# Three permuting products become transpositions, and every engine gets a new order

## The edit

The three products of block 9 become transpositions by the identity, the constants `spread` and `gather` go, and the features are permuted by the access patterns of two VectorE instructions: the copy that spreads the values over the heads' slots, and the residual's product with the gate, whose form changes from scalar-tensor-tensor to tensor-tensor. Apart from this the scheduler's model is changed: it knows more of when VectorE and GpSimd hold each other up (`port_from_on`, `PORT_EARLY`, `freed_before_end`), which modelled costs differ a little, and the step `gb` may start a block earlier. The table `NUDGE` is replaced by another, so that the order of the steps on all engines, the banks and the engines chosen for some steps are new for the whole kernel.

```diff
-TABLE_LOAD = 1.283
-PORT_SWITCH = 0.04
+TABLE_LOAD = 1.42
+PORT_EARLY = {DVE: 0.17, POOL: 0.09}
...
 NUDGE = {
...
-        add(POOL, "gb", 0.424, (DVE, "sum", L3_SELF - 1, s), (DVE, "G", L3_SELF, 0))
+        add(POOL, "gb", 0.424, (DVE, "sum", L3_SELF - 2, s), (DVE, "G", L3_SELF, 0))
...
-            add(PE, "RS", 0.223, (DVE, "factors"), fills=("RS",))
+            add(PE, "RS", 0.109, (DVE, "factors"), fills=("RS",))
...
-            add(PE, "V", 0.223, (DVE, "T"), fills=("V",))
+            add(PE, "V", 0.109, (DVE, "T"), fills=("V",))
...
-        add(ACTE, f"exp{g}", 1.26, (DVE, f"max{g}"))
-        add(DVE, f"rcp{g}", 0.084, (ACTE, f"exp{g}"), empties=f"S{g}")
+        add(ACTE, f"exp{g}", 1.278, (DVE, f"max{g}"))
+        add(DVE, f"rcp{g}", 0.09, (ACTE, f"exp{g}"), empties=f"S{g}")
...
-def waits_for_port(key):
-
-    return key[0] == DVE and (key[1] in ("norm", "squares", "factors", "heads", "keys")
-                             or key[1] == "sum" and key[2] >= L3_SELF) or key[1][:4] == "prob" or key[1] in (*SUMS, "xb")
+def port_from_on(key):
+
+    _, step, b, _ = key
+    if step == "norm" and b == 0 or step == "sum" and b >= L3_SELF:
+        return 0.21, 0.0
+    if step in ("norm", "heads") or step[:4] == "prob":
+        return 0.0, 0.0
+    return (0.0, 0.13) if step in ("squares", "factors", "keys", "xb", *SUMS) else None
+
+
+def freed_before_end(key):
+
+    return {"power": 0.12, "inverse": 0.6}.get(key[1], 0.0)
...
-        if port[key] and e == DVE and pool_from <= start - 0.06 < pool_to:
-            start = pool_to + PORT_SWITCH
+        if e == DVE and port[key] and pool_from < start + port[key][0] < pool_to - PORT_EARLY[DVE]:
+            start = pool_to - PORT_EARLY[DVE] - port[key][0] + port[key][1]
+        elif e == POOL and port_from <= start < port_to - PORT_EARLY[POOL]:
+            start = port_to - PORT_EARLY[POOL]
...
-                    mm(bank(u, 0, N), hsq[p], c("ident"), start=True, stop=True).then_inc(done[PE], 1)
+                    nc.tensor.transpose(bank(u, 0, N), hsq[p], c("ident")).then_inc(done[PE], 1)
...
-                        mm(bank(u, 0, D), hT[p][:, :], c("spread"), start=True, stop=True).then_inc(done[PE], 1)
+                        nc.tensor.transpose(bank(u, 0, D), hT[p][:, :], c("ident")).then_inc(done[PE], 1)
...
-                    wt = c("gather") if b == L3_SELF else weights({3: "proj1", 4: "out1", 10: "out3"}[b])
...
+                    if b == L3_SELF:
+                        nc.tensor.transpose(bank(u, 0, D), hT[p][:, :], c("ident")).then_inc(done[PE], 1)
...
+                if b == L3_SELF:
+                    tt(of_head(xn[p][:, :]), bank(u, 0, D).rearrange("p (j r e) -> p r j e", r=T4, e=HD),
+                       of_head(gates[p][:, 0:D]), ALU.mult).then_inc(vector_part, 1)
...
-                    nc.vector.tensor_copy(own_features[p], bank(u, at, at + D).rearrange("p (j r e) -> p r j e", r=T4, e=HD))\
+                    stored = "p (r j e) -> p r j e" if b == L3_SELF else "p (j r e) -> p r j e"
+                    nc.vector.tensor_copy(own_features[p], bank(u, at, at + D).rearrange(stored, r=T4, e=HD))\
```

More of the change, by code:

```diff
@@ L34 @@
 for _n, _w in [("ident", 128), ("neghalf", 1), ("cos", 128), ("sin", 128), ("negsin", 128), ("center", 128),
-               ("mean8", H), ("spread", 128), ("gather", 128), ("rowmask", 4)]:
+               ("mean8", H), ("rowmask", 4)]:
     CONST[_n] = slice(_c, _c + _w)
@@ L375, in steps_of @@
         add(DVE, "PV", 0.24, (PE, "MX1"), empties="PV")
-        add(PE, "PJ", 0.223, (DVE, "PV"), fills=("PJ",))
+        add(PE, "PJ", 0.109 if b == L3_SELF else 0.223, (DVE, "PV"), fills=("PJ",))
         add(DVE, "sum", 0.2 if b < L3_SELF else 0.525, (PE, "PJ"), total, empties="PJ")
@@ L415, in is_transpose @@
 def is_transpose(key):
-    return key[1] in ("T", "CT") or key[1][:2] == "PT"
+    return key[1] in ("T", "CT") or key[1][:2] == "PT" or key[2] == L3_SELF and key[1] in ("RS", "V", "PJ")
 def wait_of(key, engine):
@@ L531, in schedule @@
     table_for = {key: table_of(key) for key in cost}
-    port = {key: waits_for_port(key) for key in cost}
+    port = {key: port_from_on(key) for key in cost}
     ahead = {key: AHEAD.get(KIND[key[2]]) if key[0] == PE and key[1][0] == "S" else None for key in cost}
@@ L541, in schedule @@
     end, bank_of, table, array = {}, {}, "exp", "whole"
-    pool_from = pool_to = 0.0
+    pool_from = pool_to = port_from = port_to = 0.0
     turned = []
@@ L608, in schedule @@
                     best = (score, key, start, open_[:n], e, waits)
-            if best is not None and (choice is None or best[2] < choice[2]):
-                choice = best
-        _, key, start, banks, e, waits = choice
+            if best is not None:
+                best += (best[2] + (port[best[1]][0] if e == DVE and port[best[1]] else 0.0),)
+                if choice is None or best[-1] < choice[-1]:
+                    choice = best
+        _, key, start, banks, e, waits, _ = choice
         for taker in cost_on[key]:
@@ L623, in schedule @@
         if e == POOL:
-            pool_from, pool_to = start, free[e]
+            pool_from, pool_to = start, free[e] - freed_before_end(key)
+        elif e == DVE and port[key]:
+            port_from, port_to = start + port[key][0], free[e]
         if turning[key]:
@@ L1160, in step_of @@
                         pe.wait_ge(done[by], count)
-                    wt = c("gather") if b == L3_SELF else weights({3: "proj1", 4: "out1", 10: "out3"}[b])
                     vacated()
-                    mm(bank(u, 0, D), hT[p][:, :], wt[:, :],
-                       start=True, stop=True).then_inc(done[PE], 1)
+                    if b == L3_SELF:
+                        nc.tensor.transpose(bank(u, 0, D), hT[p][:, :], c("ident")).then_inc(done[PE], 1)
+                    else:
+                        mm(bank(u, 0, D), hT[p][:, :], weights({3: "proj1", 4: "out1", 10: "out3"}[b])[:, :],
+                           start=True, stop=True).then_inc(done[PE], 1)
             set_up()
@@ L1410, in residual_sum @@
                 i = b - L3_SELF
+                of_head = lambda t: t.rearrange("p (r j e) -> p r j e", r=T4, e=HD)
                 if fresh(dve, gates_loaded[p], 16 * (s // STREAMS + 1)):
                     dve.wait_ge(gates_loaded[p], 16 * (s // STREAMS + 1))
-                stt(out=xn[p][:, :], in0=bank(u, 0, D), scalar=0.5 if b == L3_FF else 1.0,
-                    in1=gates[p][:, i * D:(i + 1) * D], op0=ALU.mult, op1=ALU.mult).then_inc(vector_part, 1)
+                if b == L3_SELF:
+                    tt(of_head(xn[p][:, :]), bank(u, 0, D).rearrange("p (j r e) -> p r j e", r=T4, e=HD),
+                       of_head(gates[p][:, 0:D]), ALU.mult).then_inc(vector_part, 1)
+                else:
+                    stt(out=xn[p][:, :], in0=bank(u, 0, D), scalar=0.5 if b == L3_FF else 1.0,
+                        in1=gates[p][:, i * D:(i + 1) * D], op0=ALU.mult, op1=ALU.mult).then_inc(vector_part, 1)
                 parts[0] += 1
@@ L1717, in constants @@
     t[:, CONST["center"]] = np.eye(128) - np.repeat(mean8, HD, axis=1)
-    spread = np.eye(128)[:, OUT_FEATURE]
-    t[:, CONST["spread"]], t[:, CONST["gather"]] = spread, spread.T
     member = (p[:, None] // HD) % T4 == np.arange(T4)[None, :]
```

## What the kernel has to compute

```python
h = modulate(ln(x), shift_sa, scale_sa)
q = ln(_heads(h, H)) * qn_w + qn_b          # H = 16 heads of 8 features
k = ln(_heads(h, H)) * kn_w + kn_b
v = _heads(h, H)
attn = jax.nn.softmax(jnp.einsum('bhqd,bhkd->bhqk', q, k) * scale, axis=-1)
h = _unheads(jnp.einsum('bhqk,bhkd->bhqd', attn, v))
x = x + gate_sa[:, None, :] * h
```

## The kernel as it stood

| what | value |
|---|---|
| median of 3 executions | 1442.89 us (1442.88 to 1444.26) |
| profiled execution | 1445.14 us, span 1443.3 us |
| TensorE matmul, busy | 1382.3 us, 96% |
| VectorE, busy | 1295.3 us, 90% |
| ScalarE, busy | 1093.2 us, 76% |
| GpSimd, busy | 899.8 us, 62% |
| mean granted TensorE clock | 0.994 |

### One profiled run, no edit

How to read it: one execution, slowest core, us unless ns; L and a number is a source line. 1 busy time by engine, 2 the same in 40 slices (tenths; PEclk the granted TensorE clock), 3 DMA queues, 4 the chain that set the end, 5 groups by cost and what they waited for, 6 DMA issues and landing times.

```text
span 1443.3 us, 40587 instructions
## 1 busy us (share of the span) xinstructions
PE 1382.3 (96%) x15146; PEld 1162.5 (81%) x15146; DVE 1295.3 (90%) x3547; ACT 1093.2 (76%) x4945; POOL 899.8 (62%) x1017
## 2 busy tenths in 40 slices
PE   6999999999989999999999999999999999999987
PEld 5888878888876888888788887778787888878865
DVE  7898999987999998898998999998989998988898
ACT  1668888866877888788885876757888977886766
POOL 4667667644776676556566575785776654665564
PEclk9999999999999999999999999999999999999999
DMA  9400000000000000000000000000000000000000
GB/s 295 134 2 2 2 2 7 2 2 17 9 2 8 14 2 2 2 7 2 7 2 22 9 3 20 6 4 8 2 2 2 2 2 9 11 2 7 13 7 7
DMA packets 17557, 23.81 MB, mean 16 GB/s; under 512 B 4672, under 2 KB 13904, under 8 KB 17360
## 3 DMA queue, kind: packets, MB, share of 16 engines
q1 hardware_dynamic: 15664, 17.49, 4.0%
q10 hardware_dynamic: 1696, 3.72, 0.7%
HBM read 20.13 MB, written 1.07 MB: 15 GB/s over the span
## 4 chain that ended last, share of the span: by engine, by line
PE 59%; DVE 27%; ACT 8%; POOL 4%; issue 1%; ACTq 0%; DMA 0%; SPq 0%; DVEq 0%
PE ps L978 11%; PE ps L1102 10%; DVE negmax L1499 6%; PE ps L1143 6%; PE ps L1129 6%; PE ps L994 5%; ACT E L1192 5%; PE ps L1065 3%; PE ps L1004 3%; PE ps L1092 3%; PE ps L1116 3%; PE ps L1079 3%; PE ps L1154 2%; DVE E L1664 2%; POOL E L1333 2%; DVE E L1567 2%
## 5 line engine op out<-in xcount | busy, mean ns | idle before, releaser
L1192 ACT ACTIVATE E<-ps,negmax 128x128 f32<-128x128 f32 x2048 | 678.4, 494 | 63.7 <-DVE negmax L1499 62.8
L1340 POOL TENSOR_TENSOR E<-E,rinv 128x512 f32<-128x512 f32 x482 | 501.1, 1050 | 280.4 <-DVE rinv L1508 278.9
L1192 ACT ACTIVATION_READ_ACCUMULATOR E<-ps,negmax 128x1 f32 x2048 | 555.5, 304 | 0.0
L1499 DVE TENSOR_REDUCE negmax<-ps 128x4 f32<-128x512 f32 x512 | 326.8, 680 | 29.7 <-PE ps L1065 14.7
L1102 PE MATMUL ps<-consts,E 128*128 128x128 f32 x2048 | 287.0, 277 | 10.7 <-POOL E L1340 7.1
L1102 PEld LDWEIGHTS ps<-consts,E 128*128 128x128 f32 x2048 | 229.9, 142 | 60.4 <-POOL E L1340 30.8
L1230 ACT ACTIVATE E<-ps 128x512 f32<-128x512 f32 x262 | 164.7, 655 | 97.9 <-PE ps L1102 96.9
L1333 POOL TENSOR_TENSOR E<-E,prod 128x512 f32<-128x512 f32 x124 | 160.9, 1308 | 40.3 <-DVE prod L1570 35.1
L1664 DVE COPY E<-ps 128x512 f32<-128x512 f32 x250 | 167.0, 679 | 7.7 <-PE ps L1102 6.6
L1279 POOL TENSOR_TENSOR rstd<-ve,consts 128x1 f32<-128x1 f32 (+1 forms) x192 | 111.8, 584 | 57.6 <-DVE ve L1452 55.9
L1129 PE MATMUL ps<-E,VV 128*64 128x128 f32 x2048 | 130.6, 277 | 1.4 <-ACT E L1230 0.9
(11 more groups left out here) (155 smaller groups left out, 2720.4 us busy)
## 6 DMA issues: line engine op xcount, KB each, us to landing
VV<-all_gates SPq DMA_DIRECT2D x16, 192.0 KB, 3.0
w_f<-res_f SPq DMA_DIRECT2D x6, 256.0 KB, 9.8
w_cq<-res_cq SPq DMA_DIRECT2D x2, 512.0 KB, 9.9
w_co<-res_co SPq DMA_DIRECT2D x2, 512.0 KB, 13.2
w_f<-res_f SPq DMA_DIRECT2D x2, 512.0 KB, 8.4
out_x<-X SPq DMA_DIRECT2D x16, 64.0 KB, 1.5
E<-in_x SPq DMA_DIRECT2D x15, 64.0 KB, 1.9
w_ck<-res_ck SPq DMA_DIRECT2D x2, 384.0 KB, 11.1
```

The source lines that it names most:

```text
L1192: last = nc.scalar.activation(E[p][:, h, :], bank(u, j * N, (j + 1) * N), ACT.Exp, bias=negmax[p][:, h:h + 1], accum_out=bank(u, j * N, j ...
L1340: tt(e, e, rinv[p][:, T4 * g:T4 * g + T4].unsqueeze(2).broadcast_to([N, T4, N]), ALU.mult).then_inc(done[POOL], 1)
L1499: nc.vector.tensor_reduce(negmax[p][:, T4 * g:T4 * g + T4], bank(u).rearrange("p (h m) -> p h m", h=T4), AX, ALU.max, negate=True).then_in ...
```

## Forecast, written ahead of the run

The prediction took TensorE, busy for 1382.3 of 1443.3 us, to bound the kernel. From 1442.9 us it took 5 for shorter products and 7 for a better order, giving about 1431 us, range 1417 to 1444.

## On the chip

The edit cost 1.2% of the run time.

The changed kernel takes 1462.32 us (median of four, 1461.57 to 1463.6) against 1443.58 us for the kernel before, measured in the same rounds: a ratio of 1.0125 with a 95% interval of 1.0105 to 1.0145. It is slower by about 1.3%, where the prediction had it faster.

What follows compares the result with a forecast made beforehand.

Steps and rivals of the forecast that it cites:

- That TensorE sets the time, with 61 us of idleness to win: Whole kernel: TensorE busy 1382.3 of 1443.3 us, so a better order can win at most about 61 us of idleness.
- That an order with GpSimd's work in mind wins back some of it, 7 us: Order of all engines: placing held-up VectorE instructions with GpSimd's work in mind wins 7 us, with wide uncertainty.
- That 4 to 6 us of TensorE's shorter work reach the end: Last narrow self-attention: 48 products made transpositions save 6.9 us of TensorE, 59% to 90% of it on the path.
- That the permuting costs VectorE nothing: VectorE instructions that now permute keep their sizes, the residual's product only loses a scalar; nothing counted.
- The strongest way to the other side: Order tuned to waits the chip lacks, TensorE idle 15 us more: 1453 us; slower by over 0.2% had chance 0.13.

## Afterwards

### Why the prediction was wrong

The forecast was about 1431 us (range 1417 to 1444): some 5 us less from three shorter TensorE products and 7 us less from a better order. The kernel took 1462.32 us.

**The main cause.** One edit in the scheduler's rules let the step `gb`, the product of a gate with a bias row on GpSimd, start right after the residual sum of block 7 and not after that of block 8. The transfer that brings this gate is issued after the same sum, and the scheduler knows nothing of it. So GpSimd stood idle for 61.6 us ahead of these 16 steps in the changed kernel, some 45 us of it behind transfers that take 3.0 us (median) to land and 16 us for sums that came late, and with it stood whatever came next in its row: reciprocal roots that the normalisation needs, probabilities that TensorE transposes. With these 16 steps moved eight places back in GpSimd's row, and nothing else changed, the kernel took 1433.73 us, 0.9912 of the kernel before, where the changed kernel took 1462.32 us, 1.0125 of it. So the early place costs 1.0125 / 0.9912 = 1.0215, some 27 us by the profiled spans to 31 us by the ratios, and the rest of the change is a gain of 0.9%. The kernel before with `gb` moved to the earlier place took 1509.17 us, 4.3% longer than without.

**That TensorE sets the time, with 61 us of idleness to win: it held as far as it was tested.** TensorE has 59% of the chain that ended last in the kernel before and 63% to 66% in the changed kernel and in those with `gb` later. The changed kernel has 11.3 us more idleness than the kernel before and 5.2 us more busy time; with `gb` later it has 53.4 us of idleness, 7.6 less than before. What the forecast left out is that TensorE's busy time moves too, for the same instructions, with the granted clock.

**That an order with GpSimd's work in mind wins back some of it, 7 us: this step failed for the kernel as it was changed.** In place of 7 us less idleness there were 11.3 us more. What was missed is that the same edit of the model removed a delay that had covered a transfer. It could be read ahead: the page before lists the transfer of the gates, 16 times, 3.0 us to landing, and the kernel's code issues it after the sum to which the diff moves `gb`. The forecast named the order but priced no line of the scheduler's diff.

Without that edit's effect the order does gain. With `gb` later and the products kept, the kernel takes 1436.25 against 1445.29 us: 9 us. That this is near 7 is in part luck, for the 7 was an estimate without a sum, and its reason is not shown to be the cause. The hold-ups did shrink: the normalisation on VectorE fell from a mean of 409 to 378 ns in the changed kernel and the additions behind it from 548 to 402 and from 623 to 387 ns, together 176 x 0.031 + 32 x 0.146 + 16 x 0.236 = 14 us of VectorE less. But of the 10.5 us of idleness that TensorE loses with `gb` later and the products kept, 6.3 had stood ahead of the transpositions of the probabilities (10.7 us before, 4.4 then) and only 1.2 ahead of that of the features, which the normalisation feeds. The new order also gives 57 of GpSimd's 482 scalings of probabilities to VectorE. Which of the two brought the gain was not tried separately.

**That 4 to 6 us of TensorE's shorter work reach the end: mis-sized.** The saving itself is there: the three groups took 13.9 us in place of 20.5. In the old order nothing of it arrived (1.0001, interval 0.999 to 1.0011): TensorE's total fell by 0.7 us only, as 5.7 us went into other groups, most of which fits a mean granted clock of 0.991 in place of 0.994, and the idle time grew by 2.3 us. In the new order, without the wait, it is 2.5 us by the medians, with intervals that also allow nothing.

**That the permuting costs VectorE nothing: right.** With the three transpositions and the permuting patterns alone, in the old order, VectorE's busy time is 1293.9 us, where it was 1295.3, and the gate's product has a median of 279 ns, where the gates' products of the last three blocks together had 281.

**The strongest way to the other side** was put at 1453 us: an order tuned to waits that the chip doesn't have, with 15 us more of TensorE idleness and 5 us of products saved. Mainly it came out the other way round, a wait that the chip has and the model lacks. The idleness rose by less, 11.3 us, but the busy time rose by 5.2 us where it was to fall by 5. Against the same kernel with `gb` later, the early place costs TensorE 18.9 us of idle time and 8.2 us of busy time at a lower granted clock.

### What to carry to other kernels

When a dependency in a scheduler is relaxed, look up in the code which transfer or semaphore (the counter that tells an engine that something is done) the instruction really waits for, and what issues that: here a step that nobody needed soon blocked its engine's whole row, because it stood where its data were still on their way. The Trainium skill says the same of one transfer in "DMA: Bandwidth & Descriptors", section "Rules for kernel authors": issue it early, compute, and wait for it late; this trace agrees, with 61.6 us of idle time at the early place, some 45 of it behind the issued transfers, and none eight places later. And TensorE time that is taken out should not be booked in full: 6.4 us taken out in the old order gave nothing.

### What the runs showed of the hardware that was not expected

Less TensorE work can leave the time as it was, with a lower granted clock beside it. With only the three transpositions in the old order, 6.4 us of TensorE's work went and its total fell by 0.7 us. Eight of ten runs had a granted clock of 0.991 or 0.992, where 12 of 13 of the kernel before had 0.993 or more. In the profiled execution products some 2 us behind a shortened one ran at 1.2 GHz, where they had run at 2.4: 0.77 us in place of 0.49. That the shortening caused it is not shown.

A stall of TensorE came with a second price. Of the 27.1 us that the early `gb` cost in the changed kernel, 8.2 us were the same TensorE instructions at a lower clock (0.991 in place of 0.998 in the profiled executions; the other runs with `gb` later had 0.996); in the kernel before with the early `gb` it was 20.5 of 65.4 us (0.981 in place of 0.994).

The same wait can have very different prices: 61.6 us on GpSimd cost about 27 us where the order had been made around the early step, and 64.9 us cost 65.4 us where the step was pushed into an order with a fuller GpSimd. Why the second was so dear is not shown.
